# Embedding, causal attention and routed experts on one core: order of the first keys, place of two transposes, a bias row, six gates and the warming

**Trace summary.** How to read it: one execution, slowest core, us unless ns; L and a number is a source line. 1 busy time by engine, 2 the same in 40 slices (tenths; PEclk the granted TensorE clock), 3 DMA queues, 4 the chain that set the end, 5 groups by cost and what they waited for, 6 DMA issues and landing times.

```text
span 298.9 us, 10367 instructions
## 1 busy us (share of the span) xinstructions
PE 239.9 (80%) x3953; PEld 183.9 (62%) x3953; DVE 195.2 (65%) x490; ACT 136.2 (46%) x282; POOL 101.2 (34%) x107
## 2 busy tenths in 40 slices
PE   0588634888989898989888736259999999999992
PEld 0353512656767676767657625127888888888881
DVE  6879891465769797979667873725566565566541
ACT  1055407188686858585857612003433433433330
POOL 5634312064372535352426152022222233322112
PEclk9999995699999999999999985559999999999998
DMA  5799000000303050504051211022121111221000
GB/s 152 247 355 391 5 0 2 0 3 12 135 8 140 2 178 5 178 4 177 4 178 41 67 63 58 3 70 72 35 72 55 48 55 54 90 63 53 20 10 0
DMA packets 7722, 23.21 MB, mean 78 GB/s; under 512 B 1805, under 2 KB 2319, under 8 KB 6529
## 3 DMA queue, kind: packets, MB, share of 16 engines
q1 hardware_dynamic: 5504, 16.52, 15.7%
q0 software_dynamic: 2176, 6.07, 6.6%
HBM read 18.53 MB, written 4.54 MB: 77 GB/s over the span
## 4 chain that ended last, share of the span: by engine, by line
PE 62%; DVE 22%; ACT 6%; issue 5%; DMA 2%; POOL 2%; POOLq 0%; DVEq 0%; SPq 0%; ACTq 0%
PE banks L1488 7%; PE banks L1502 5%; DVE mx_b L841 5%; PE banks L1197 4%; PE banks L1490 4%; PE banks L1489 4%; PE banks L1334 4%; PE banks L1504 4%; PE banks L1503 4%; PE banks L1223 4%; PE banks L1269 4%; PE banks L1213 3%; ACT probs L612 3%; PE banks L1229 2%; PE banks L1260 2%
## 5 line engine op out<-in xcount | busy, mean ns | idle before, releaser
L687 ACT ACTIVATE junk<-banks,col 128x128 f32<-128x128 f32 x112 | 31.9, 368 | 71.3 <-PE banks L1490 71.3
L1488 PE MATMUL banks<-probs,wh 128*128 128x128 f16 x224 | 46.3, 220 | 0.3 <-issue 0.2
L1490 PE MATMUL banks<-probs,wl 128*128 128x128 f16 x224 | 46.0, 218 | 0.0
L1489 PE MATMUL banks<-probs,wh 128*128 128x128 f16 x224 | 45.9, 218 | 0.0
L841 DVE TENSOR_REDUCE mx_b<-banks 128x8 f32<-128x512 f32 (+2 forms) x24 | 26.8, 1144 | 24.4 <-PE banks L1223 24.4
L475 POOL TENSOR_TENSOR wl<-shared,wh 128x1024 f16<-128x1024 f32 x16 | 33.9, 2138 | 20.0 <-ACT wh L638 20.0
L512 POOL DMA_INDIRECT shared<-tokrows,from_rows x14 | 13.9, 996 | 62.4 <-DVE shared L1095 50.8
L1502 PE MATMUL banks<-wh,probs 128*128 x112 | 30.7, 274 | 0.6 <-DVE probs L1104 0.3
L1504 PE MATMUL banks<-wl,probs 128*128 x112 | 30.5, 272 | 0.0
L1503 PE MATMUL banks<-wh,probs 128*128 x112 | 30.5, 272 | 0.0
L1488 PEld LDWEIGHTS banks<-probs,wh 128*128 x224 | 21.6, 96 | 7.6 <-issue 2.7
(11 more groups left out here) (185 smaller groups left out, 605.6 us busy)
## 6 DMA issues: line engine op xcount, KB each, us to landing
shared<-w_exp SPq DMA_DIRECT2D x8, 1024.0 KB, 5.5
tokrows<-rows SPq DMA_DIRECT2D x8, 256.0 KB, 3.8
rb<-rows_b SPq DMA_DIRECT2D x1, 1154.0 KB, 10.1
shared<-w_small SPq DMA_DIRECT2D x2, 512.0 KB, 6.6
shared<-patches SPq DMA_DIRECT2D x3, 296.0 KB, 4.1
shared<-w_patch SPq DMA_DIRECT2D x3, 256.0 KB, 4.4
rb<-rows_b SPq DMA_DIRECT2D x2, 256.0 KB, 4.4
tokrows<-rows SPq DMA_DIRECT2D x8, 64.0 KB
```

The costliest lines, as they stand in the source:

```text
L687: act.activation(gf[:, n, :], hidden[par][n // 4][:, (n % 4) * P:(n % 4 + 1) * P], ACT.Gelu, bias=col[:, bass.ds(e * KF + (6 + n), 1)], sc ...
L1488: mm(o, wh[k][:, bass.ds(at, P)], xs[par][:, 0, k, :], start=k == 0, stop=False)
L1489: mm(o, wh[k][:, bass.ds(at, P)], xs[par][:, 1, k, :], start=False, stop=False)
L1490: last = mm(o, wl[k][:, bass.ds(at, P)], xs[par][:, 0, k, :], start=False, stop=k == K2 - 1)
```

**Timings so far.**

| what | value |
|---|---|
| time, median of 3 runs | 303.15 us (303.12 to 303.56) |
| profiled execution | 300.92 us, its span 298.9 us |
| mean granted TensorE clock | 0.932 |
| TensorE (PE) busy | 239.9 us, 80% |
| VectorE (DVE) busy | 195.2 us, 65% |
| ScalarE (ACT) busy | 136.2 us, 46% |
| GpSimd (POOL) busy | 101.2 us, 34% |

**Reference program.**

```python
# B=8 sequences of 37 image tokens + 128 text tokens, width 256, 16 heads, 4 experts
h_img = patches @ W + b (cls token ahead) + pos
h_txt = layernorm(token_W[ids] + type_W[types] + pos_W) * ln_w + ln_b
h = concat(h_img, h_txt)                     # (8, 165, 256)
x = layernorm(h)
Q, K, V = x @ Wq.T + bq, x @ Wk.T + bk, x @ Wv.T + bv
Q, K = rope(Q), rope(K)
y = softmax(causal(Q @ K.T / 4)) @ V
h = h + y @ Wo.T + bo
x = layernorm(h)
idx = argmax(x @ Wg + bg)                    # one of 4 experts for each row
h = h + (gelu(x @ W1[idx] + b1[idx]) @ W2[idx] + b2[idx])
```

**Change tried.** On ScalarE the masked keys of batch 1, the values of batch 0 and the split of the output weights stand ahead of the norm of text group 1; on VectorE the scaling of group 1 is cut in two pairs between the maxima of batch 0 and 1, its statistics after the maxima of batch 1. The four transposing steps of group 1 go into batch 0 of the attention, through the bank that holds the queries, and the norm's output has a tile of its own. The output bias is no longer added on GpSimd to the residual; it is split into a high and a low f16 row, and a seventh matmul with a row of ones adds it. The gates of text tile 5 and image tile 0 are made by matmuls too, so six tiles are. The ten warming matmuls after the expert numbers are read are gone; 8, 8 and 7 stand in three places of the tail.

```diff
@@ GpSimd @@
-            def bias_txt(g):
-                pool.wait_ge(txt_n[1].sem, txt_n[1].at(g))
-                h = group(h_txt[:, :, :], g)
-                pool.tensor_tensor(h, h, row("bo").unsqueeze(1).to_broadcast([P, TG, D]), ALU.add).then_inc(txt_bo.sem, 1)
...
@@ ScalarE, before and in the batches @@
-            normalise_txt(1, 1)
             keys_by_head(1)
             v_rows(0)
             w_small_high(O_COLS, 5)
+            act.wait_ge(ld_rows, 16)
+            act.activation(bo2[0:1, :], row("bo")[0:1, :], ACT.Copy, scale=WS).then_inc(bo_parts, 1)
+            act.activation(bo_hi[RG:RG + 1, :], row("bo")[RG:RG + 1, :], ACT.Copy, scale=WS).then_inc(bo_parts, 1)
             maxima_high(0)
-            transposed_txt(1)
             w_split(*w_halves[0])
+            normalise_txt(1, 1)
...
                 exps(t)
+                if t == 0:
+                    transposed_txt(2)
                 if t + 1 < B:
                     v_rows(t + 1)
+                if t == 0:
+                    transposed_txt(3)
@@ VectorE @@
-                if t >= 2:
+                if 2 <= t < 7:
                     gate(t - 2, 0, t % 2, t - 2)
                 if t == 7:
-                    image_gate(0)
+                    rows_only(5, 0, 1, P)
+                    rows_only(0, 1, 2, img_rows(0)[1])
...
                     maxima(t + 2)
+                if t == 0:
+                    transposed_txt(2)
+                    dve.wait_ge(bo_parts, 2)
+                    v.scalar_tensor_tensor(bo2[RG:RG + 1, :], row("bo")[RG:RG + 1, :], WS, bo_hi[RG:RG + 1, :],
+                                           ALU.mult, ALU.subtract).then_inc(bo_ok, 1)
                 normalise(t, 0)
+                if t == 0:
+                    transposed_txt(3)
...
             maxima(0)
-            weigh_txt(1)
+            weigh_pair(1, 0)
             maxima_last(0)
+            weigh_pair(1, 1)
             maxima(1)
             maxima_low(0)
+            weighed_txt(1)
             maxima_last(1)
-            transposed_txt(1)
@@ TensorE @@
-        turn = (bank[3], bank[4], *bY)
+        turn = (bank[3], bank[4], bQ, bQ)
...
-                        last = mm(bk[0:m, 0:D], at(a, k), w[:, k, :], start=k == 0 and c == 0, stop=k == K2 - 1 and c == 2)
-                last.then_inc(wops[u].sem, 1)
+                        mm(bk[0:m, 0:D], at(a, k), w[:, k, :], start=k == 0 and c == 0, stop=False)
+                mm(bk[0:m, 0:D], ones2[:, 0:m], bo2[:, :], start=False, stop=True).then_inc(wops[u].sem, 1)
...
+                else:
+                    pe.wait_ge(nm_lo.sem, nm_lo.at(1))
+                    transpose_txt(1, 0)
                 products(t, 0, range(3))
...
                 products(t, 1)
+                if t == 0:
+                    pe.wait_ge(tt_lo, B // 2 - 1)
+                    transpose_txt(1, 1)
...
                 if t + 3 < B:
-                    if t + 3 == TG:
+                    if t == 0:
                         pe.wait_ge(tt_lo, B // 2)
                     project(t + 3, 0)
...
             maxima(1)
             maxima_rows(0)
+            maxima_last(1)
             project(2, 0)
             project(2, 1)
-            maxima_last(1)
-            transpose_txt(1)
@@ TensorE, the tail @@
             pe.wait_ge(ex.sem, ex.at(B - 1))
-            pe.wait_ge(ynorm.sem, ynorm.at(B - 1))
             gate_rows(0)
             gate_rows(1)
-            text_output(7)
             gate_logits(0)
             gate_logits(1)
-            image_output(2)
+            keep_awake(8, bS[2], onesb, cb[:, 0:512])
             gate_rows(2)
             gate_rows(3)
+            text_output(7)
+            image_output(2)
             gate_logits(2)
             gate_logits(3)
+            gate_rows(4)
+            gate_rows(5)
+            pe.wait_ge(ynorm.sem, ynorm.at(B - 1))
+            gate_logits(4)
+            gate_logits(5)
...
             last.then_inc(rank_ps, 1)
+            keep_awake(8, bank[7], onesb, cb[:, 0:512])
...
             last.then_inc(rows_ps, 1)
+            keep_awake(7, bank[7], onesb, cb[:, 0:512])
...
             e = expert(0)
-            keep_awake(10, bank[7], onesb, cb[:, 0:512])
             expert_x(0, 0, 0)
-            expert_x(1, 1, 0)
             for n in range(KF):
                 first(0, 0, e, n)
+                if n == 3:
+                    expert_x(1, 1, 0)
```

More of the change, by code:

```diff
@@ L130, in program @@
                 for i in range(2)]
+        bo2 = sb("bo2", [2 * RG, D], f16)
+        bo_hi = sb("bo_hi", [2 * RG, D], f16)
+        ones2 = sb("ones2", [2 * RG, P], f16)
         bqk64 = sb("bqk64", [P, 4], f32)
@@ L178, in program @@
         pr = probs[:, :].rearrange("p (h n) -> p h n", h=HEADS)
-        x1t = [probs[:, i * TG * D:(i + 1) * TG * D].rearrange("p (b n) -> p b n", b=TG) for i in range(2)]
+        x1t = [probs[:, 0:TG * D].rearrange("p (b n) -> p b n", b=TG), sb("x1t1", [P, TG, D], f32)]
         vv = [sb(f"vv{i}", [P, HEADS, 2 * HD], f32) for i in range(2)]
@@ L273, in program @@
         txt_n = [steps(f"txt_n{i}", "n0 n1 n2 n3") for i in range(2)]
-        txt_bo = steps("txt_bo", "b")
+        bo_parts, bo_ok = sem("bo_parts"), sem("bo_ok")
         prep = sem("prep")
         tt_ps, tt_hi, tt_lo = sem("tt_ps"), sem("tt_hi"), sem("tt_lo")
-        for x in (txt_a, txt_b, *txt_off, *txt_rs, *txt_n, txt_bo):
+        for x in (txt_a, txt_b, *txt_off, *txt_rs, *txt_n):
             x.head = 0
@@ L305, in program @@
         wlo = steps("wlo", "l0 l1")
-        LAST = ((6, 0, 0, 6, P), (1, 1, 3, B + 1, img_rows(1)[1]), (7, 0, 1, 7, P), (2, 1, 4, B + 2, img_rows(2)[1]))
+        LAST = ((5, 0, 1, 5, P), (0, 1, 2, B, img_rows(0)[1]), (6, 0, 0, 6, P), (1, 1, 3, B + 1, img_rows(1)[1]), (7, 0, 1, 7, P), (2, 1, 4, B + 2, img_rows(2)[1]))
         gxt, gcp, glog = (steps(n, "t") for n in ("gxt", "gcp", "glog"))
         gated = sem("gated")
+        blog = (bS[0], bS[1], bY[0])
         for x in (gxt, gcp, glog):
@@ L446, in _ @@
             w_small_low(O_COLS, 7)
-            def bias_txt(g):
-                pool.wait_ge(txt_n[1].sem, txt_n[1].at(g))
-                h = group(h_txt[:, :, :], g)
-                pool.tensor_tensor(h, h, row("bo").unsqueeze(1).to_broadcast([P, TG, D]), ALU.add).then_inc(txt_bo.sem, 1)
-            def bias_img(i):
-                m = img_rows(i)[1]
-                pool.tensor_tensor(h_img[0:m, i, :], h_img[0:m, i, :], row("bo")[0:m, :], ALU.add).then_inc(img_rs, 1)
             def image_columns(b):
@@ L478, in _ @@
             w_low(*w_halves[0])
-            pool.wait_ge(ld_rows, 16)
-            bias_txt(0)
-            pool.wait_ge(img, 4 * IT + 2)
             for t in range(B):
@@ L484, in _ @@
                     image_columns(t - 1)
[L485 to L488, removed]
                 if t == 7:
@@ L545, in normalise_txt, with transposed_txt @@
                                    bias=off_txt[:, u, b:b + 1], scale=rs_txt[:, u, b:b + 1]).then_inc(txt_n[u].sem, 1)
[L547 to L552, removed]
+            def transposed_txt(q):
+                act.wait_ge(tt_ps, q + 1)
+                act.activation(xT[:, 0, :, 2 * q:2 * q + 2, IMG:T],
+                               turn[q][:, :].rearrange("p (k b n) -> p k b n", k=K2, b=2), ACT.Copy).then_inc(tt_hi, 1)
             def images_high(i):
@@ L572, in _ @@
             transposed_txt(0)
+            transposed_txt(1)
             for i in range(IT):
@@ L662, in _, with gate_columns @@
             w_small_high(O_COLS, 5)
+            act.wait_ge(ld_rows, 16)
+            act.activation(bo2[0:1, :], row("bo")[0:1, :], ACT.Copy, scale=WS).then_inc(bo_parts, 1)
+            act.activation(bo_hi[RG:RG + 1, :], row("bo")[RG:RG + 1, :], ACT.Copy, scale=WS).then_inc(bo_parts, 1)
             maxima_high(0)
-            transposed_txt(1)
             w_split(*w_halves[0])
+            normalise_txt(1, 1)
             for t in range(B):
                 batch(t)
-            turned(7)
-            for n in range(len(LAST)):
+            def gate_columns(n):
                 m = LAST[n][4]
@@ L675, in _ @@
                                ACT.Copy).then_inc(gcp.sem, 1)
+            gate_columns(0)
+            gate_columns(1)
+            turned(7)
+            for n in range(2, len(LAST)):
+                gate_columns(n)
             act.activation(gelu_first[:, :], zero[:, :], ACT.Gelu).then_inc(spare, 1)
@@ L735, in embed_txt, with weigh_pair, weighed_txt @@
                     statistics_txt(0, g)
[L737 to L744, removed]
+            def weigh_pair(g, half):
+                h = h_txt[:, TG * g + 2 * half:TG * g + 2 * half + 2, :]
+                dve.wait_ge(txt_n[0].sem, txt_n[0].at(g, f"n{2 * half + 1}"))
+                v.tensor_tensor(h, h, over_two(row("ln_w")), ALU.mult).then_inc(txt_b.sem, 1)
+                dve.wait_ge(txt_b.sem, txt_b.at(g, f"w{half}"))
```

(50 more changed lines are left out.)

**Outcome.** Change in run time: -4.3%.

The changed kernel takes 290.77 us (median of 4 runs, 288.56 to 291.4) against 303.36 us (303.12 to 304.29): ratio 0.957, 95% interval 0.951 to 0.962. The forecast was 289.2 us.

A forecast was written before the change was run, and what follows sets the result against it. The prediction took three stretches as bound by chains between engines, not by one full engine. Its terms, 8 + 5 + 2 - 0.3 = 14.7 us less, gave 288.5 us, taken back to 289.2 us, between 286.0 and 293.5 us.

The forecast's parts named there:

- First scores 10 us earlier: Before the batches: batch 1's keys, no longer behind group 1's norm, let first scores start near 50 us instead of 60.2 us.
- 2 us given back in batch 0: Batch 0: two VectorE subtractions (1.28 us) and waits for ScalarE before batch 3's projection cost 2 us, leaving net 8 us.
- the bias on TensorE: Attention outputs: the seventh matmul costs about 0.11 us for each of 11 outputs, mostly beside the exponentials; 0.3 us more.
- Transposing steps inside batch 0: Start and batch 0, within net 8 us less; slower case has TensorE waiting for both steps and the norm, 305 us.
- 5 us at the end of attention: Batch 7 and last outputs and logits: 2.3 us from gates plus 2.5 us from warming and order, net 5 us less.
- The gates: Batch 7: eight multiply-and-sum operations leave VectorE's chain, about 3 us, of which products of batch 7 let 2.3 us through.
- the 2.5 us forecast: Last outputs and logits, at clock 0.50: warming ahead of them and both outputs ahead of the logits give 2.5 us.
- 2 us at the gather: Before the first expert: ten warming matmuls end at 200.84 us, the gather lands near 198.5 us; about 2 us less.
- the three gains: Net 8 us before the batches, 5 us at the end of attention, 2 us at the first gather.

**Why the prediction was right, and where its terms were off.**

**The main cause.** The gain is above all that of the keys of batch 1 no longer standing behind the norm of text group 1. With that new order alone in the kernel before, the time was 296.04 us against 304.05 us, 8.0 us (5 to 9 us by the interval) where the whole change brings 12.6 us; with the old start put back into the changed kernel it was 297.57 us against 290.77 us. TensorE had been idle for 8.75 us, now 1.79 us, ahead of the maxima of batch 1, behind a chain of statistics on VectorE, a power on GpSimd, the norm and the keys on ScalarE, of which the keys need nothing. The order is one of three engines: the keys ahead of the norm on ScalarE, the scaling and the statistics of group 1 spread between and behind the maxima on VectorE, the last maxima of batch 1 ahead of a projection on TensorE. What each brings alone was not tried.

**First scores 10 us earlier.** They were forecast near 50 us instead of 60.2 us, and came at 50.7 to 53.7 us in the four profiled runs with this program up to there. In these runs the first maxima came 0.9 to 1.9 us later than in the profiled run before, which alone had the full clock from 30 to 36 us. From the first maxima to the exponentials of batch 0 it was 29.15 us before and 20.5 us in the profiled run after; the four gave 17.9 to 20.8 us. The mean of the four is 19.6 us, 9.5 us less, so the term was about right. The trace of the changed kernel alone shows 8.6 us, since its projections of batch 2 ran at a granted clock of 0.50, the lower level of 1.2 GHz.

**2 us given back in batch 0.** This term was too small: batch 0 grew by 3.5 us, from 15.03 to 18.51 us. With the transposing steps ahead of batch 0 it is 16.33 us, so putting them in adds 2.2 us, near the forecast. The other 1.3 us were missed altogether: they are there with the steps ahead and the output bias a row for TensorE, and gone (15.03 us) with the steps ahead and the bias on GpSimd, where the weight split on GpSimd starts at the same place, 4.8 us after the exponentials. The one operation that VectorE then has more in batch 0 is the split of that row, 256 elements on one partition. It took 1.16 and 1.17 us in the two runs with the steps ahead, where a weight split on GpSimd ran at the same time. In the changed kernel it took 0.41 us, and two later operations met the weight split: the one that spreads the maxima took 1.60 us instead of 0.26 us, and a rotation 1.13 us instead of 0.51 us. The steps themselves bring that about: ScalarE reads a transpose out ahead of its part of the weight split, so GpSimd starts 10.0 us after the exponentials of batch 0 where it is 4.7 us with the steps ahead. The forecast of 2 us had the two subtractions (1.28 us) and waits for ScalarE in it, and no wait beside GpSimd. What the changed kernel would take without the bias split alone was not tried. The prediction priced the bias on TensorE only. There it was right: about 0.11 us a matmul, and 10.9 us instead of 10.6 us from the exponentials of batch 6 to those of batch 7.

The Trainium skill, "SBUF — State Buffer", section "SBUF: two separate sides", says that VectorE, in an operation with two SBUF inputs, and a GpSimd operation that reads SBUF hold a shared port pair in turns, each for its whole instruction. By that rule these operations would wait for the GpSimd instruction to end, and the traces agree: 1.16 against 0.41 us, 1.60 against 0.26 us, 1.13 against 0.51 us.

**Transposing steps inside batch 0.** The prediction took this as part of a gain. It is none: with the steps ahead of batch 0 the kernel took 290.96 us, with them inside 290.77 us. They share the query bank, so the projection of batch 3 waits until VectorE has read them out.

**5 us at the end of attention.** It was 3.7 us (29.97 to 26.26 us from the exponentials of batch 6 to the sort). The gates were near: 2.3 us forecast, and the outputs of the last batch start 1.65 us earlier than before, 1.9 us earlier than with the two tiles' gates back on VectorE. That run took 292.11 us, 1.3 us more than the changed kernel. The rest was 2.06 us (9.45 to 7.39 us from the start of these outputs to the sort) for the 2.5 us forecast, which the prediction gave to the warming and the order together. Without warming ahead of the outputs it is 26.5 us from the exponentials of batch 6 to the sort (the ten matmuls back in their old place) or 27.1 us (none at all) against 26.3 us, so that warming gives 0.2 to 0.9 us; these two runs have the same program up to there, and the 0.7 us between them is the spread. The rest is there without warming. The order explains it, though the old order was not put back alone: before, 1.39 us of logits stood between the last two outputs, and now the outputs follow each other and the logits of the first two tiles are made ahead of them. Where the same 8 matmuls ended 3.9 us ahead of the outputs, in the run with the two tiles' gates back on VectorE, the outputs ran at 0.50 to 0.55; where they ended 0.25 us ahead, in the changed kernel, at 1.00.

**2 us at the gather.** Right: 1.99 us less from the gather's row numbers to the first expert matmul. The time with the ten warming matmuls in their old place was 293.56 us, and 291.45 us with no warming at all, 2.1 us. That the first expert then runs at half clock until about 196.3 us was not in the sum, but it costs little: from its first matmul to the end it is 96.94 us, and 96.77 us with the ten back and the expert at the full clock, 0.2 us. Before it was 96.38 us; the other 0.4 us go with the second pair of transposes, which took the last 0.34 us ahead of the first expert matmul and now stands among the first layer's.

In sum, the forecast of 14.7 us less, taken back to 289.2 us, met 12.6 us less. The direction and the three gains held, the one at the end of attention with 3.7 us for 5 us. The 2 us given back in batch 0 were 3.5 us, as the bias split on VectorE and the waits beside GpSimd were left out. With 0.6 us more from the first expert matmul to the end these parts make 9.5 - 3.5 + 3.7 + 2.0 - 0.6 = 11.1 us; the other 1.5 us of the medians' 12.6 us are put to no part and are less than the spread of the runs, so that the nearness of the total is in part luck.

**What to carry to other kernels.**

When an engine's program holds two jobs of which only one waits for a long chain, put the free one first: here four key instructions, 1.7 us together, moved ahead of a norm of 2.1 us, with the order of VectorE and TensorE made to match, were worth 8 us of 303. Warming matmuls behind a landed transfer are on the path: ten of them cost about 2 us. Beside waits that stand anyway 23 of them brought nothing that the times can show (290.77 against 291.45 us). A tiny operation on one partition is not free when it stands in the chain of a batch beside another engine's long one, and its place matters as much as its size. Whether the 256-element split would be free in the start was not tried.

**What the runs showed that was not expected.**

Runs of one kernel differ by up to about 4 us, and the granted clock goes with it: the kernel before took 301.73 us at 0.932 and 305.03 us at 0.917, the changed one 288.56 us at 0.973 and 291.4 us at 0.939. In the traces of the changed start it is the place of the half clock between 40 and 56 us that differs: none of it in one run, about 10 us in another, 2.65 us of time between the two. TensorE's work ahead of it was much the same in both, 1.75 and 1.93 us busy from 40 to 44 us. The Trainium skill, "TensorE: Matmul & The Clock Gate", section "What's actually happening", says that the clock is set by a window of activity that runs free of the kernel's start, so that the same kernel shows different counts of slow matmuls. By that rule runs of one program should differ in this stretch, and the four traces do, with 17.9 to 20.8 us; where the window stood in each, no trace shows.

The wait of VectorE beside GpSimd's weight split moves with the start of that split: it falls on the bias split in the two traces with the transposing steps ahead of batch 0, and on the spreading of the maxima and a rotation in the four with the steps inside. A weight split put where it meets neither was not tried.
